# A mixture-of-experts layer feeding a recurrent network: first tokens loaded in two parts, the unit matrix behind them, and the filler matmuls dealt out anew

## The chip, the cores and the metric

One Trainium2 chip, all 8 cores. Each core works on 4 of the 32 sequences, and the cores exchange nothing. The metric is the device time of the slowest core in microseconds (us), as the median of several runs. TensorE is called PE here, VectorE DVE, ScalarE ACT, GpSimd POOL, SyncE SP.

## The reference

```python
# x: (32, 256, 256), cond: (32, 256)
# layer 0: a mixture of experts with one shared expert, added to x
shared = (silu(x @ sw1.T) * (x @ sw3.T)) @ sw2.T            # hidden 512
s = sigmoid(x @ router_w.T + (cond @ router_t_w.T)[:, None])  # 8 experts
idx = top_k(s + router_bias, 2)
gates = s[idx] / (sum(s[idx]) + 1e-9)                        # 0.5 each where the sum is <= 1e-9
routed = sum_e combine[e] * (gelu(x @ rw1[e].T) @ rw2[e].T)  # hidden 128 each
x = x + (shared + routed) / 3
# layer 1: a recurrent network over time, added to x; h starts as cond
h[t] = tanh(h[t-1] @ Wh + x[t] @ Wx + b)                     # 256 steps, 256 wide
out = x + h
```

## The kernel before, in words

Features lie on the partitions (256 features are two parts k = 0 and 1 of 128), tokens on the free axis. Time is cut into four chunks of 64 steps; a chunk of 4 sequences is 256 tokens, so a matmul of the layer 0 is 128x128 by 128x256. Layer 0 of a chunk is 28 units: T0 to T15 go up (T0 to T7 the shared expert's gate and value in turn, T8 to T15 the routed experts), D0 to D11 go down. From chunk 1 on a unit takes 6 matmuls of 256 columns: an operand is split into a rounded high part and the remainder (x_hi, x_lo, w_hi, w_lo), and three products are summed for each of two halves. In chunk 0 the units T0 to T3 and all D units are done whole, in f32.

The order of work on each engine is written out. Three lists, FIRST_PE, FIRST_ACT and FIRST_DVE, set the order up to the first recurrent step; each name is a step (T4 is an up unit, low0 the remainder of the first split weights, pick the making of a small table out of the unit matrix, time_bias the router's bias from cond). After them runs the loop over the recurrent steps t = 0 to 254. One step on PE is weights_low (4 matmuls) and weights_high (4 matmuls), which finish z of the next state; ACT then takes tanh of it twice (state_high L867, state_full L873), DVE takes the difference of the two (state_low L1143), and PE needs both for the next step. Behind weights_high PE gets fillers, up to its next wait: block matmuls of the next chunk's layer 0, and, once a chunk's layer 0 is whole, the 14 matmuls that put its input into the recurrent sums (2 of the bias b, then 12 of Wx, in the order: k = 0 with x1_hi and w_hi, x1_hi and w_lo, x1_lo and w_hi, two halves each, then the same for k = 1). When nothing is left, the fillers are idle matmuls on ones.

plan() deals the fillers out. RATE is 3 a step, one more in the first MORE_STEPS steps, one less in the steps of LOGIT_STEPS (0, 2, 4, 6, 8, 12, 16, 20), which carry a matmul of the later chunks' router logits instead. INPUT_RATE is how many of the 14 inputs go into one step; they count among the step's fillers. work_tables(), later_tables() and routing_steps() derive from these numbers the steps in which ACT and DVE do their part of each unit.

Loads come through two queues. SP's queue carries x of chunk 0 (256 KB), then the weights in 16 pieces (T0 128 KB, T1 128 KB, "T2 T3" 256 KB, "T4 T5" 256 KB, and so on), with x of the later chunks between them. ACT's queue carries small: cond, both router weights, router bias, expert ranks and the 128x128 unit matrix (EYE, columns 56 to 183), 92 KB together. PE starts with WARM_UPS = 9 matmuls on ones, which need no load.

## Time and profile before

| | |
|---|---|
| median of 3 runs | 225.06 us (224.94 to 226.55) |
| the profiled execution's own time | 224.54 us |
| its span on the slowest core (core 7) | 222.8 us |
| spans of the eight cores | 221.7 to 222.8 us |
| PE busy | 218.5 us (98%) |
| DVE busy, ACT busy | 118.7 us (53%), 104.0 us (47%) |
| first state (L873) on core 7 | 37.38 us after the span's start |

The span runs from the first instruction to the last on one core; the profiled execution's time has some 1.7 us more around it. PE's busy share says little here: the fillers keep it busy while a step waits for ACT and DVE, so what counts is the distance from one state to the next, and what stands ahead of the first state.

### The profile page before, as it was taken

How to read it: one execution, taken by the hardware profiler on the slowest of the kernel's cores; microseconds unless marked ns; L12 is line 12 of the kernel's file. 1: busy time of each engine (PE TensorE's matmuls, PEld its weight loads, DVE VectorE, ACT ScalarE, POOL GpSimd, SP SyncE). 2: the span in 40 equal slices, each digit the busy share in tenths (PEclk: the TensorE clock that was granted, in tenths of full speed). 3: DMA queues.
4: the chain of work that ended last, by engine and by line, in shares of the span. 5: the costliest groups of instructions: out<-in, count | busy, mean ns of one | idle time of the engine just before them, and what ended most of it. 6: DMA issues, size and time to landing. Idle time of an engine off the chain costs nothing.

```text
span 222.8 us, 7538 instructions; the slowest of 8 cores (221.7 to 222.8 us)
## 1 busy us (share of the span) xinstructions
PE 218.5 (98%) x3038; PEld 193.6 (87%) x3038; DVE 118.7 (53%) x519; ACT 104.0 (47%) x637; POOL 1.6 (1%) x11
## 2 busy tenths in 40 slices
PE   7998999999999999999999999999999999999996
PEld 6988898999888888888888898888898888888885
DVE  1597876576888655546654464566643222222221
ACT  3353531575666545456554454465543333333331
POOL 2000000000000000000000000000000000000000
PEclk9999999999999999999999999999999999999999
DMA  5996000050000140800000001000000010000010
GB/s 141 287 316 216 3 0 0 6 191 3 1 3 3 28 168 10 205 28 3 1 3 3 0 3 53 3 0 3 3 0 4 3 49 3 3 0 3 4 35 15
DMA packets 5143, 10.04 MB, mean 45 GB/s; under 512 B 834, under 2 KB 2292, under 8 KB 4724
## 3 DMA queue, kind: packets, MB, share of 16 engines
q1 hardware_dynamic: 4964, 9.47, 14.0%
q8 instruction: 24, 0.39, 0.7%
q10 hardware_dynamic: 144, 0.09, 0.2%
q14 instruction: 11, 0.09, 0.1%
HBM read 8.48 MB, written 1.07 MB: 43 GB/s over the span
## 4 chain that ended last, share of the span: by engine, by line
PE 91%; DVE 3%; DMA 3%; SPq 1%; issue 1%; ACT 0%
PE up L472 37%; PE rec L472 36%; PE acc L472 17%; DMA w_raw<-w_in 3%; DVE w_lo L930 1%; SPq L419 1%; DVE u L1061 1%; DVE hs_first L1072 0%; ACT w_hi L788 0%; PE spare L472 0%; DVE g L1061 0%; DVE gate_parts L1018 0%; SPq L415 0%; DVE x L1138 0%; DVE hit L979 0%
## 5 line engine op out<-in xcount | busy, mean ns | idle before, releaser
L1143 DVE TENSOR_TENSOR state_parts<-spare,state_parts 128x8 f16<-128x8 f32 x255 | 42.4, 166 | 89.1 <-ACT spare L873 86.8
L873 ACT ACTIVATE spare<-rec 128x8 f32<-128x8 f32 x256 | 41.7, 163 | 92.3 <-PE rec L472 92.2
L472 PE MATMUL rec<-state_parts,wh_hi 128*128 128x8 f16 (+1 forms) x1036 | 65.4, 169 | 0.2 <-ACT spare L873 0.2
L472 PE MATMUL rec<-state_parts,wh_lo 128*128 128x4 f16 x1020 | 64.5, 168 | 0.0
L472 PEld LDWEIGHTS rec<-state_parts,wh_lo 128*128 128x128 f16 x1020 | 42.5, 97 | 20.0
L867 ACT ACTIVATE state_parts<-rec 128x8 f16<-128x8 f32 x255 | 44.3, 174 | 7.7 <-PE rec L472 7.7
L472 PE MATMUL up<-ones 128*128 128x256 f32 x225 | 45.5, 307 | 0.0
L472 PEld LDWEIGHTS rec<-state_parts,wh_hi 128*128 128x128 f16 x1036 | 42.7, 96 | 0.5 <-issue 0.4
L472 PEld LDWEIGHTS up<-ones 128*128 128x128 f32 x225 | 31.5, 188 | 0.0
L472 PE MATMUL up<-x_hi,w_hi 128*128 128x256 f32 x120 | 30.7, 310 | 0.8 <-DVE g L1061 0.6
L472 PE MATMUL up<-x_hi,w_lo 128*128 128x256 f32 x120 | 30.2, 306 | 0.0
L472 PE MATMUL up<-x_lo,w_hi 128*128 128x256 f32 x120 | 28.1, 299 | 0.0
L472 PEld LDWEIGHTS up<-x_hi,w_hi 128*128 128x128 f32 x120 | 20.0, 189 | 1.8 <-DVE g L1061 0.8
L472 PEld LDWEIGHTS up<-x_hi,w_lo 128*128 128x128 f32 x120 | 19.6, 188 | 0.0
L472 PEld LDWEIGHTS up<-x_lo,w_hi 128*128 128x128 f32 x120 | 19.1, 189 | 0.0
L472 PE MATMUL acc<-hs_lo,w_hi 128*128 128x256 f32 x72 | 18.3, 309 | 0.0
L472 PE MATMUL acc<-hs_hi,w_hi 128*128 128x256 f32 x72 | 18.3, 306 | 0.0
L472 PE MATMUL acc<-hs_hi,w_lo 128*128 128x256 f32 x72 | 18.1, 307 | 0.0
L830 ACT ACTIVATE g<-up 128x256 f32<-128x256 f32 x32 | 12.5, 390 | 7.1 <-PE up L472 7.0
L1091 DVE TENSOR_TENSOR hs_lo<-hs,hs_hi 128x256 fp32r<-128x256 f32 x36 | 15.1, 421 | 0.3 <-issue 0.3
L838 ACT CAST hs_hi<-hs 128x256 fp32r<-128x256 f32 x36 | 14.7, 408 | 0.1
L1061 DVE SCALAR_TENSOR_TENSOR g<-g,up 128x256 f32<-128x256 f32 x32 | 13.1, 411 | 0.0
(105 smaller groups left out, 201.8 us busy)
## 6 DMA issues: line engine op xcount, KB each, us to landing
w_raw<-w_in SPq DMA_DIRECT2D x14, 256.0 KB, 8.4
gate_bc<-scratch SPq DMA_DIRECT2D x3, 1024.0 KB, 6.2
x<-x_in SPq DMA_DIRECT2D x4, 256.0 KB, 7.8
out<-x SPq DMA_DIRECT2D x6, 128.0 KB, 2.4
w_raw<-w_in SPq DMA_DIRECT2D x2, 128.0 KB, 3.6
small<-s_in SPq DMA_DIRECT2D x1, 256.0 KB, 9.4
out<-x SPq DMA_DIRECT2D x2, 96.0 KB, 1.9
small<-s_in ACTq DMA_DIRECT2D x1, 92.0 KB, 3.6
```

The lines of the kernel that those rows point to most:

```text
L419: sp.dma_start(w_raw[:, a:b], w_in[a * P:b * P].rearrange("(p n) -> p n", p=P)).then_inc(w_loaded[n], 16)
L472: return pe.matmul(dst, w, v, start=start, stop=stop, skip_group_check=True)
L830: ins = act.activation(g[b][:, :], up_bank(c, tile), ACT.Erf, scale=math.sqrt(0.5))
L838: act.copy(hs_hi[b % 6][:, :], hs[b % 4][:, :]).then_inc(hs_hi_done, 1)
L867: act.activation(high_part(t), z(t), ACT.Tanh, scale=1.0 / Z_SCALE).then_inc(h_hi_done, 1)
L873: act.activation(state(t), z(t), ACT.Tanh, scale=1.0 / Z_SCALE).then_inc(h_done, 1)
L930: dve.tensor_tensor(w_lo[:, a:b], w_raw[:, a:b], w_hi[:, a:b].bitcast(F32), ALU.subtract).then_inc(w_lo_done, 1)
L1061: dve.scalar_tensor_tensor(out=into[:, :], in0=g[b][:, :], scalar=1.0, in1=up_bank(c, tile), op0=ALU.add, op1=ALU.mult).then_inc(half_done, 1)
L1091: dve.tensor_tensor(hs_lo[b % 6][:, :], hs[b % 4][:, :], hs_hi[b % 6][:, :].bitcast(F32), ALU.subtract).then_inc(hs_lo_done, 1)
L1143: dve.tensor_tensor(low_part(t), state(t), high_part(t), ALU.subtract).then_inc(h_lo_done, 1)
```

## The change

Three parts. (1) x of chunk 0 comes as two loads of 128 KB, k = 0 ahead of the weights on SP's queue, k = 1 behind small on ACT's queue; small loses the unit matrix, which comes as a load of its own (64 KB) on SP's queue behind the piece "T6 T7"; who needs x waits for the half or for both, and who needs the unit matrix waits for it. (2) On PE time_bias stands between T0 and T1 instead of behind T1, and on DVE pick moves from ahead of time_bias to behind low3. (3) INPUT_RATE goes from 2 to 3 and MORE_STEPS from 8 to 2; with plan()'s rule adapted, an input step after the bias holds 3 inputs and nothing else.

```diff
--- before.py
+++ after.py
@@ -76,6 +76,7 @@
     _ends.append(_ends[-1] + len(_piece) * UNIT_COLS)
 PIECES = list(zip(_ends, _ends[1:])) + [(WX, W_COLS)]
 X_AFTER = (5, 7, 11)
+EYE_AFTER = 4
 
 
 def place(unit):
@@ -124,8 +125,9 @@
         for n in range(1, CHUNKS):
             whole, lagged = len(blocks[n]) == CHUNK_MMS, blocks[n] and blocks[n][-1] + INPUT_LAG <= t
             if whole and len(inputs[n]) < (BIAS_MMS + INPUT_MMS if lagged else BIAS_MMS):
-                inputs[n] += [t] * INPUT_RATE
-                free -= INPUT_RATE
+                taken = [t] * (min(INPUT_RATE, BIAS_MMS + INPUT_MMS - len(inputs[n])) if lagged else BIAS_MMS)
+                inputs[n] += taken
+                free -= len(taken)
         for _ in range(free):
             if len(blocks[c]) == CHUNK_MMS and c + 1 < CHUNKS:
                 c += 1
@@ -137,8 +139,8 @@
 
 
 
-RATE, INPUT_RATE = 3, 2
-MORE_STEPS = 8
+RATE, INPUT_RATE = 3, 3
+MORE_STEPS = 2
 BLOCK_STEPS, INPUT_STEPS, IDLE_STEPS = plan()
 
 
@@ -213,7 +215,7 @@
 
 
 FIRST_PE = (
-    "T0 T1 time_bias logits0 T2 T3 T4 T5 T6 T7 T8 T9 D0 D1 T10 T11 turn_gates0 D2 T12 T13 spread0 spread1 spread2 "
+    "T0 time_bias T1 logits0 T2 T3 T4 T5 T6 T7 T8 T9 D0 D1 T10 T11 turn_gates0 D2 T12 T13 spread0 spread1 spread2 "
     "D3 T14 T15 left4 spread3 left5 left6 logits1 left7 left8 left9 left10 left11 right4 right5 right6 "
     "right7 right8 start right9 right10 right11 inputs"
 ).split()
@@ -222,10 +224,10 @@
     "squash7 squash8 squash9 bias squash10 wh squash11 wx x1 split6 split7 scores1 split8 split9 split10"
 ).split()
 FIRST_DVE = (
-    "low_x0 half0 product0 cond pick time_bias first_route0 low0 first_route1 first_route2 first_route3 "
+    "low_x0 half0 product0 cond time_bias first_route0 low0 first_route1 first_route2 first_route3 "
     "first_route4 half1 first_route5 first_route6 product1 low1 first_route7 first_route8 half2 "
     "first_route9 first_route10 product2 low2 first_route11 first_route12 half3 first_route13 first_route14 "
-    "product3 low3 first_route15 first_route16 first_route17 first_route18 first_route19 first_route20 "
+    "product3 low3 pick first_route15 first_route16 first_route17 first_route18 first_route19 first_route20 "
     "first_route21 half4 low4 half5 split_gates low5 half6 half7 product4 product5 half8 product6 half9 product7 bias product8 "
     "half10 product9 half11 product10 product11 wh later_route0 later_route1 later_route2 later_route3 later_route4 later_route5 "
     "later_route6 later_route7 residual0 low_x1 later_route8 later_route9 later_route10 later_route11 later_route12 "
@@ -323,7 +325,9 @@
         small_loaded = sem("small_loaded")
         wh_loaded = sem("wh_loaded")
         b_loaded = sem("b_loaded")
-        x_loaded = [sem(f"x_loaded{c}") for c in range(CHUNKS)]
+        x_half_loaded = [sem(f"x_half_loaded{k}") for k in range(KT)]
+        x_loaded = [None] + [sem(f"x_loaded{c}") for c in range(1, CHUNKS)]
+        eye_loaded = sem("eye_loaded")
         w_loaded = [sem(f"w_loaded{i}") for i in range(len(PIECES))]
         comb_stored = sem("comb_stored")
         picks_made = sem("picks_made")
@@ -418,9 +422,12 @@
                 a, b = PIECES[n]
                 sp.dma_start(w_raw[:, a:b], w_in[a * P:b * P].rearrange("(p n) -> p n", p=P)).then_inc(w_loaded[n], 16)
 
-            load_x(0)
+
+            sp.dma_start(x[:, 0, 0], x_in[0, :, 0]).then_inc(x_half_loaded[0], 16)
             for n in range(len(PIECES)):
                 load_w(n)
+                if n == EYE_AFTER:
+                    sp.dma_start(small[:, EYE:WH], s_in[:, EYE:WH]).then_inc(eye_loaded, 16)
                 for c, after in enumerate(X_AFTER):
                     if n == after:
                         load_x(c + 1)
@@ -510,6 +517,7 @@
                 pe.wait_ge(router_step[i], ROUTER_OPS[i])
                 if i == 0:
 
+                    pe.wait_ge(eye_loaded, 16)
                     pe.wait_ge(t_bias_copied, 1)
                     for n in range(TILES_OF):
                         ins = pe.transpose(first_gates[0:LOW_ROW + EXPERTS, n * P:(n + 1) * P], gate_twice[:, n, :],
@@ -563,9 +571,9 @@
                 up_wait(0, i)
                 col = place(f"T{i}")
                 pe.wait_ge(w_loaded[piece_of(col)], 16)
-                if i == 0:
-                    pe.wait_ge(x_loaded[0], 16)
                 for k in range(KT):
+                    if i == 0:
+                        pe.wait_ge(x_half_loaded[k], 16)
                     ins = mm(up_bank(0, i), w_raw[:, col + k * P:col + (k + 1) * P], x[:, 0, k, :], k == 0, k == KT - 1)
                 ins.then_inc(up_done, 1)
 
@@ -797,7 +805,11 @@
                 act.activation(wh_hi[:, :], small[:, WH:WH + KT * DIM], ACT.Copy, scale=Z_SCALE).then_inc(wh_hi_done, 1)
 
             def split_x(c):
-                act.wait_ge(x_loaded[c], 16)
+                if c == 0:
+                    for k in range(KT):
+                        act.wait_ge(x_half_loaded[k], 16)
+                else:
+                    act.wait_ge(x_loaded[c], 16)
                 act.copy(x_hi[:, c], x[:, c]).then_inc(x_hi_done, 1)
 
             def part_x(n):
@@ -872,7 +884,8 @@
                     act.wait_ge(z_done, t)
                 act.activation(state(t), z(t), ACT.Tanh, scale=1.0 / Z_SCALE).then_inc(h_done, 1)
 
-            act.dma_start(small[:, 0:WH], s_in[:, 0:WH]).then_inc(small_loaded, 16)
+            act.dma_start(small[:, 0:EYE], s_in[:, 0:EYE]).then_inc(small_loaded, 16)
+            act.dma_start(x[:, 0, 1], x_in[0, :, 1]).then_inc(x_half_loaded[1], 16)
 
             act.wait_ge(probe_set, 1)
             act.activation(probe[:, :], probe[:, :], ACT.Sigmoid)
@@ -1027,7 +1040,7 @@
                 dve.tensor_copy(comb_t[i][:, :], turned_gates[i][0:(b - a) * EXPERTS, 0:P]).then_inc(comb_copied, 1)
 
             def make_picks():
-                dve.wait_ge(small_loaded, 16)
+                dve.wait_ge(eye_loaded, 16)
                 dve.wait_ge(picks_cleared, 1)
                 for row in (0, LOW_ROW):
                     rows = slice(row, row + EXPERTS)
```

PE, steps t = 2 to 4 of the loop, up to weights_high of step 5 (rec<-state_parts is the recurrent part, spare<-small,comb the turning of the gates, rec<-small,x a logit matmul, up<- the block matmuls). Before:

```order
L522 MATMUL spare<-small,comb 16x128
L472 MATMUL up<-x_hi,w_hi 128x256
L472 MATMUL up<-x_lo,w_hi 128x256 x2
L472 MATMUL rec<-small,x 128x8
L472 MATMUL rec<-state_parts,wh_lo 128x4 x4
L472 MATMUL rec<-state_parts,wh_hi 128x8 x4
L472 MATMUL up<-x_hi,w_lo 128x256 x2
L472 MATMUL up<-x_hi,w_hi 128x256 x2
L472 MATMUL rec<-state_parts,wh_lo 128x4 x4
L472 MATMUL rec<-state_parts,wh_hi 128x8 x4
L472 MATMUL up<-x_lo,w_hi 128x256 x2
L472 MATMUL up<-x_hi,w_lo 128x256
```

The same steps now:

```order
L530 MATMUL spare<-small,comb 16x128
L479 MATMUL up<-x_hi,w_hi 128x256
L479 MATMUL up<-x_lo,w_hi 128x256
L479 MATMUL rec<-small,x 128x8
L479 MATMUL rec<-state_parts,wh_lo 128x4 x4
L479 MATMUL rec<-state_parts,wh_hi 128x8 x4
L479 MATMUL up<-x_lo,w_hi 128x256
L479 MATMUL up<-x_hi,w_lo 128x256 x2
L479 MATMUL rec<-state_parts,wh_lo 128x4 x4
L479 MATMUL rec<-state_parts,wh_hi 128x8 x4
L479 MATMUL up<-x_hi,w_hi 128x256 x2
L479 MATMUL rec<-small,x 128x8
```

Each of the steps 2 to 7 has one block matmul less; from step 8 on a step has as many as before, and the block work of each chunk ends two steps later (chunk 1 at t = 55 instead of 53).

PE, the first two steps with Wx inputs of chunk 1 (t = 56 and 57 before, 58 and 59 now; rec<-x_hi,w_hi and the like are the inputs). Before:

```order
L472 MATMUL rec<-x_hi,w_hi 128x256 x2
L472 MATMUL up<-x_hi,w_lo 128x256
L472 MATMUL rec<-state_parts,wh_lo 128x4 x4
L472 MATMUL rec<-state_parts,wh_hi 128x8 x4
L472 MATMUL rec<-x_hi,w_lo 128x256 x2
L472 MATMUL up<-x_hi,w_lo 128x256
```

Now:

```order
L479 MATMUL rec<-x_hi,w_hi 128x256 x2
L479 MATMUL rec<-x_hi,w_lo 128x256
L479 MATMUL rec<-state_parts,wh_lo 128x4 x4
L479 MATMUL rec<-state_parts,wh_hi 128x8 x4
L479 MATMUL rec<-x_hi,w_lo 128x256
L479 MATMUL rec<-x_lo,w_hi 128x256 x2
```

Counted from the last block matmul of the chunk, the first matmul with x_lo comes one step earlier: it is now the second filler of the step behind the first inputs, and was the first filler of the step after that.

DVE ahead of the loop, around the place of pick. Before, pick stood behind cond_s<-small and ahead of t_bias<-rec, the fifth row of the engine; now it stands here:

```order
L943 TENSOR_TENSOR w_lo<-w_raw,w_hi 128x512
L1047 CAST pick<-small 8x8 x2
L1007 TENSOR_REDUCE den<-comb 128x2
L1010 SCALAR_TENSOR_TENSOR mask<-den,mask 128x16
L1013 TENSOR_SCALAR den<-den 128x2
L1015 RECIPROCAL den<-den 128x2
L1017 TENSOR_TENSOR comb<-comb,den 128x16
L1026 SCALAR_TENSOR_TENSOR gate_twice<-mask,comb 128x2x8 x2
L1074 SCALAR_TENSOR_TENSOR g<-g,up 128x256
```

Everything behind pick in this piece, the half step (L1074, L1061 before) that frees a bank for PE among it, has two instructions more ahead of it.

## Rows read from the trace of the kernel before

**Rows 1.** The page: span, and the shares of the chain that ended last

```profile
span 222.8 us, 7538 instructions; the slowest of 8 cores (221.7 to 222.8 us)
PE 91%; DVE 3%; DMA 3%; SPq 1%; issue 1%; ACT 0%
```

**Rows 2.** That chain in order of time, core 7: start us, us, what

```profile
2.59 6.42 DMA w_raw<-w_in
...
9.04 0.63 ACT w_hi L788
...
9.69 0.69 DVE w_lo L930
...
17.86 1.42 PE up L472 x12
```

**Rows 3.** Timeline, core 7: start us, us, engine line op out<-in, count, [idle before <-releaser]

```profile
4.72 2.65 PEld L472 LDWEIGHTS up<-x,w_raw 128*128 128x128 f32 x8
...
7.95 0.97 PEld L472 LDWEIGHTS spare<-small,x 128*128 128x128 f32 x8
...
8.30 0.34 DVE L1034 CAST pick<-small 8x8 fp32r<-8x8 f32 x2
...
9.05 0.17 DVE L973 TENSOR_TENSOR logit<-spare,t_bias 128x16 f32<-128x16 f32 x1 [0.21 <-PE spare L472]
...
17.58 0.41 DVE L1061 SCALAR_TENSOR_TENSOR g<-g,up 128x256 f32<-128x256 f32 x1
...
18.30 0.31 PEld L472 LDWEIGHTS up<-x_hi,w_hi 128*128 128x128 f32 x2
...
37.38 0.17 ACT L873 ACTIVATE spare<-rec 128x8 f32<-128x8 f32 x1
```

**Rows 4.** Timeline, core 5: its first split remainder and its first state

```profile
8.69 0.68 DVE L930 TENSOR_TENSOR w_lo<-w_raw,w_hi 128x512 fp32r<-128x512 f32 x1
...
36.37 0.17 ACT L873 ACTIVATE spare<-rec 128x8 f32<-128x8 f32 x1
```

**Rows 5.** Timeline, core 0: its T1 and its first split remainder

```profile
6.88 0.73 PEld L472 LDWEIGHTS up<-x,w_raw 128*128 128x128 f32 x4 [0.87 <-DMA w_raw<-w_in]
...
9.38 0.68 DVE L930 TENSOR_TENSOR w_lo<-w_raw,w_hi 128x512 fp32r<-128x512 f32 x1
```

**Rows 6.** Stretches of core 7: us, busy (count) by engine, PEclk, DMA share, GB/s

```profile
4.00:6.00 2.00, 2.00 (x7) 1.53 (x6) 0.69 (x1) 0.62 (x1) 0.40 (x1) 1.00 0.88 176
6.00:8.00 2.00, 2.00 (x12) 1.78 (x10) 0.53 (x2) 0.38 (x1) 0.00 (x0) 1.00 1.07 287
```

**Rows 7.** Timeline of ACT, core 7: states 3, 4, 9, 10, 12 and 21

```profile
40.30 0.16 ACT L873 ACTIVATE spare<-rec 128x8 f32<-128x8 f32 x1 [0.53 <-PE rec L472]
41.11 0.16 ACT L873 ACTIVATE spare<-rec 128x8 f32<-128x8 f32 x1 [0.56 <-PE rec L472]
...
44.98 0.16 ACT L873 ACTIVATE spare<-rec 128x8 f32<-128x8 f32 x1 [0.25 <-PE rec L472]
45.70 0.16 ACT L873 ACTIVATE spare<-rec 128x8 f32<-128x8 f32 x1 [0.17 <-PE rec L472]
...
47.15 0.16 ACT L873 ACTIVATE spare<-rec 128x8 f32<-128x8 f32 x1 [0.20 <-PE rec L472]
...
53.54 0.16 ACT L873 ACTIVATE spare<-rec 128x8 f32<-128x8 f32 x1 [0.17 <-PE rec L472]
```

**Rows 8.** Timeline, core 7: the first inputs of chunk 1, t = 56 and 57

```profile
78.65 0.41 ACT L844 CAST x_hi<-x 128x256 fp32r<-128x256 f32 x1
...
79.17 0.30 PEld L472 LDWEIGHTS rec<-x_hi,w_hi 128*128 128x128 f32 x2
...
79.51 0.41 DVE L1110 TENSOR_TENSOR x_lo<-x,x_hi 128x256 fp32r<-128x256 f32 x1
...
79.83 0.30 PEld L472 LDWEIGHTS rec<-x_hi,w_lo 128*128 128x128 f32 x2
```

**Rows 9.** Timeline, core 6: its T0 and T1, behind a wait of PE

```profile
5.25 1.59 PEld L472 LDWEIGHTS up<-x,w_raw 128*128 128x128 f32 x8 [0.62 <-DMA w_raw<-w_in]
```

## The prediction

> **What bounds the kernel now.** I read the page first. The chain that ended last is PE for 91% of the span, with 3% each for DVE and loads [rows 1], so the time is a chain of recurrent steps on PE with a prelude in which loads and DVE take turns with PE. The other views are read for these two pieces.
>
> The prelude: the chain in order of time shows on core 7 one load of 6.42 us that ends at 9.01, a split on ACT at 9.04 and its remainder on DVE at 9.69 [rows 2]. By the order of SP's issues that load, the fourth behind x, is the piece "T4 T5". How much the start of that remainder (low0) decides is seen by two cores: from it to the first state pass 37.38 - 9.69 = 27.69 us on core 7 and 36.37 - 8.69 = 27.68 us on core 5 [rows 3, 4]. So whatever moves low0 on the slowest core moves the end by the same amount, and whatever happens on PE ahead of low0 counts only if it moves low0. On core 0 low0 stood at 9.38, behind a T1 that had waited 0.87 us for its weights [rows 5]: there PE's own order decides, not "T4 T5".
>
> The loop: between states 12 and 21 a step takes (53.54 - 47.15) / 9 = 0.71 us [rows 7]. These steps carry three fillers, of which one is sometimes a logit matmul. The distance from state j to state j + 1 holds the fillers of step t = j - 1, since they lie between weights_high of t and of t + 1. So states 3 to 9 show t = 2 to 7, and they are 44.98 - 40.30 = 4.68 us apart, 0.78 a step [rows 7].
>
> **The change, part by part.**
>
> *Fourth matmuls.* Steps 2 to 7 lose one filler each. Step 8, with two block matmuls and a logit, takes 45.70 - 44.98 = 0.72 [rows 7], as the steady step does within the rounding; that is the form which steps 2, 4 and 6 now get, and 3, 5 and 7 get the steady form. Below 0.71 the step is held by ACT and DVE, so a fifth or sixth of the filler's price is not paid back: a block matmul takes 1.42 / 12 = 0.118 [rows 2], the gain is 4.68 - 6 x 0.71 = 0.42, or 0.07 a step. Step 2 also turns gates on PE and takes 41.11 - 40.30 = 0.81 [rows 7]; 0.81 - 0.118 = 0.69 lies under the floor, so it too comes down to 0.71. If it did not, it would keep its 0.10. **-0.42**, ends -0.32 and -0.42. The idle matmuls at the other end become six fewer as well, and this is worth nothing, because steps with three idle matmuls are at the floor already.
>
> *What the plan's shift does to DVE.* States 10 to 12 take 47.15 - 45.70 = 1.45, that is 0.03 over two steady steps [rows 7]; in step 9 DVE has both a product and a remainder of 256 columns, and state_low stands behind them. The new plan has no such pair that early. The same pair in steps 32, 93 and 154 moves to 34, 95 and 156 and stays. **-0.03**, ends 0 and -0.03.
>
> *Three inputs a step.* In each chunk from the second on, the first x1_lo matmul is now the second filler of its step. The rows of chunk 1 give its timing: low_x1 on DVE runs 79.51 to 79.92, the fillers of the step behind it begin at 79.83, so the second one would begin at 79.83 + 0.118 = 79.95 [rows 2, 8]. If the hand-over takes 0.02, as from ACT's split to DVE's remainder (9.04 + 0.63 to 9.69 [rows 2]), it is in time; if it takes 0.11, as from x1_hi (78.65 + 0.41) to the input that waited for it at 79.17 [rows 8], it comes at 80.03, 0.08 late. A step has 0.118 - 0.07 = 0.05 to spare, so at most 0.03 is left a chunk, 0.09 in three. The wait for x1_hi itself stays: it is the first input, three steps behind the last block matmul, as before. What is late next would be weights_low of the next state. **+0.05**, ends 0 and +0.09.
>
> *Loads.* Ahead of "T4 T5" stand 64 KB less: the unit matrix now comes behind "T6 T7". Between 6 and 8 us core 7 moved 287 GB/s, between 4 and 6 us 176 [rows 6]: 65.5 KB are 0.23 us by the one and 0.37 by the other. I take 0.23, since most of "T4 T5" flows after 6 us. low0 cannot gain more than 0.47: it also stands behind the logit step, which ends at 9.05 + 0.17 = 9.22 [rows 3], and PE's order up to the logits has the same length as before. The other end: two loads from two queues in shorter rows could as well delay the piece; no row prices that, and I bound it by the distance between the low0 of cores 0 and 7, 9.69 - 9.38 = 0.31 [rows 3, 5]. **-0.23**, ends -0.47 and +0.31.
>
> Here it matters whether queues share. On SP's own queue 128 KB less stand ahead of "T4 T5" (x's second half has gone to ACT's queue), which at 287 GB/s would be 0.46 us; in both queues together it is the 64 KB. The 16 DMA engines were busy for 0.88 and 1.07 of these stretches [rows 6], which speaks for counting both. The Trainium skill, page "DMA: Bandwidth & Descriptors", section "Issuing engines are not separate DMA queues", says that loads started by different engines run on the same 16 DMA engines and interleave, and that this saves only issue time. By that rule the term is 0.23, and without it 0.46; the trace's busy share agrees with it.
>
> *x earlier.* T0 on core 7 starts at 4.72 [rows 3] directly behind the warm-ups, with no wait in its row; a half of x that comes earlier has nothing to release there. ACT's additional issue lies ahead of work that waits for x anyway. **0**, with the second half's delay as a rival below.
>
> *time_bias between T0 and T1.* The PE work up to the logits is the same in another order. On core 0 it fills part of T1's wait of 0.87 [rows 5]; on core 7, where low0 waits for the load, it moves nothing. **0**.
>
> *pick.* Its 0.34 us at 8.30 lay ahead of a DVE wait of 0.21 for the logits at 9.05 [rows 3], so its absence there gains nothing while the load decides. Behind low3 it delays the half step of 17.58 by 0.34: that then ends at 17.58 + 0.41 + 0.34 = 18.33. PE's next up unit, which needs the bank it frees, loaded weights at 18.30 [rows 3], without a wait, and PE is the chain there [rows 2]. So PE is held by 0.03 plus a hand-over, 0.14 at most by the 0.11 above. The unit matrix itself is long there. **+0.08**, ends 0 and +0.14.
>
> **Sum:** -0.42 - 0.03 + 0.05 - 0.23 + 0.08 = -0.55 us. Against the profiled execution's own 224.54 us this is 223.99. The median of the runs is 0.52 above that execution, and the measured result will again be a median, so I forecast 225.06 - 0.55 = **224.5 us**. The terms' ends together: -0.42 - 0.03 + 0 - 0.47 + 0 = -0.92 (224.1), and -0.32 + 0 + 0.09 + 0.31 + 0.14 = +0.22 (225.3).
>
> **Rivals.**
>
> *The loads bring nothing on the slowest core.* Which core is slowest depends on how its loads land: low0 lies at 8.69, 9.38 and 9.69 on cores 5, 0 and 7 [rows 3 to 5], so 0.23 can vanish in that scatter. Then -0.32: 224.7 us.
>
> *The loads bring all they can.* low0 at the logits' limit of 9.22 on core 7, and core 0 relieved by time_bias: -0.42 - 0.03 + 0.05 - 0.47 + 0.08 = -0.79, 224.3 us.
>
> *The loop does not gain.* Steps 2 to 7 are long for another reason than their fourth filler, such as the gates or chunk 1's first units. Then only -0.23 + 0.13 = -0.10 is left, 225.0 us. Against it: step 8 is short at once [rows 7].
>
> *Slower: the second half of x holds T0.* It is issued behind small on ACT's queue. If it lands after T0's first two passes, PE stands still in the middle of T0. Core 7 needed 2.65 us for the eight passes of T0 and T1 [rows 3], core 6 only 1.59 [rows 9]; the clock column reads 1.00, the 2.4 GHz level, from 4 to 8 us on core 7 [rows 6], but some of its passes took twice as long as core 6's. If the wait kept PE at that slow pace through the rest, T0 and T1 would take 2 x 1.59 = 3.18 instead of 2.65, the logits 0.97 more [rows 3], and time_bias about half of that, 0.49 (an estimate from the logits' row, with half their matmuls): 9.05 + 0.53 + 0.97 + 0.49 = 11.04 for the logit step, low0 at about 11.2, 1.5 us later than 9.69. With -0.32 from the rest that is +1.2, 226.3 us. It decides from a landing of about 4.72 + 2 x 2.65 / 8 = 5.4 us on, and the result is slower than now once low0 comes later than 9.69 + 0.32 = 10.0. Against it: core 6's PE stood still for 0.62 us just ahead of T0 and was the faster one [rows 9].
>
> **Chances.** Forecast 0.55, loads nothing 0.2, loads all 0.12, loop nothing 0.08, slower 0.05. About 1% (2.25 us) is what a measurement of this kernel can tell from no change; no case reaches it, so within 1% gets 0.95, and for what I have not seen faster gets 0.02 and slower 0.03. The range takes in the first four cases with the ends of the loads and some scatter of the runs' median: 223.8 to 225.4.
>
> **What would show it.** States 3 to 9 at 4.26 us; low0 on the slowest core near 9.5 and 27.8 us from there to the first state (0.08 for pick); no new wait of PE at the second filler of steps 59, 120 and 181; T0 at 4.72 with no wait for x. The prediction is wrong if low0 moves later, if T0 waits in its middle, or if those input steps grow by more than 0.03 each.

## The result, and the profile after

The changed kernel took 224.56 us in the median of 22 runs (224.29 to 225.30); the kernel before, on the same chip, 225.07. The ratio is 0.9967, 95% interval 0.9954 to 0.9980. Forecast were 224.5 us. Executions in which cores of a die ran at a lower clock, or which took over 1.5% longer than the shortest of their kernel, are left out of every ratio and every median of the table below; of the last two kernels below too few are left for a ratio, so only their traces speak, and the profile of "both halves on SP" comes from an execution of 228.16 us that is left out in this way.

The page of the changed kernel (span, shares of the chain that ended last) answers to [rows 1]. Lines have moved: L472 is now L479 (matmuls), L867 and L873 are L879 and L885 (the two passes of a state), L930 is L943 (split remainder), L1061 is L1074, L1034 is L1047:

```profile
span 222.9 us, 7529 instructions; the slowest of 8 cores (221.6 to 222.9 us)
DMA packets 5431, 10.04 MB, mean 45 GB/s; under 512 B 994, under 2 KB 2708, under 8 KB 5012
PE 91%; DVE 3%; DMA 3%; SPq 1%; issue 1%; ACT 0%
```

The span is no shorter than before, 222.9 against 222.8; one execution does not show a gain of 0.2 to 0.3%. The eight cores' mean in this profile is 222.24, in that of before 222.25. So the steps must be read one by one. First the chain in order of time on core 0, the slowest now (start us, us, what), which answers to [rows 2]:

```profile
2.62 6.52 DMA w_raw<-w_in
9.16 0.63 ACT w_hi L796
9.81 0.69 DVE w_lo L943
```

Still one load, its split and its remainder low0: the load took 6.52 us where it took 6.42, and low0 stands at 9.81 where it stood at 9.69 on the slowest core of before. In this execution nothing of the -0.23 for the loads is seen. Now the loop: ACT's timeline on core 0, states 3, 4, 9, 10 and 12, against [rows 7]:

```profile
40.56 0.16 ACT L885 ACTIVATE spare<-rec 128x8 f32<-128x8 f32 x1 [0.53 <-PE rec L479]
41.27 0.16 ACT L885 ACTIVATE spare<-rec 128x8 f32<-128x8 f32 x1 [0.47 <-PE rec L479]
...
44.81 0.16 ACT L885 ACTIVATE spare<-rec 128x8 f32<-128x8 f32 x1 [0.17 <-PE rec L479]
45.52 0.16 ACT L885 ACTIVATE spare<-rec 128x8 f32<-128x8 f32 x1 [0.17 <-PE rec L479]
...
46.95 0.16 ACT L885 ACTIVATE spare<-rec 128x8 f32<-128x8 f32 x1 [0.47 <-PE rec L479]
```

States 3 to 9 are 44.81 - 40.56 = 4.25 apart instead of 4.68, six steps of 0.71; the step that also turns the gates fell from 0.81 to 0.71. States 9 to 12 fell from 2.17 to 2.14. Behind these the trace of before had one more loss, which the prediction had not seen. DVE's timeline of the kernel before, core 7, around t = 80:

```profile
96.32 0.42 DVE L1091 TENSOR_TENSOR hs_lo<-hs,hs_hi 128x256 fp32r<-128x256 f32 x1 [0.27 <-issue]
...
96.66 0.16 DVE L1143 TENSOR_TENSOR state_parts<-spare,state_parts 128x8 f16<-128x8 f32 x1
```

DVE stood 0.27 us with nothing that the profile names, so a remainder began late, state_low had to wait behind it until 96.66, and the next state came 0.06 late. In the changed kernel this step is at the floor.

The prelude, core 0, timeline of T0 to the first state:

```profile
5.33 1.36 PEld L479 LDWEIGHTS up<-x,w_raw 128*128 128x128 f32 x4 [0.70 <-DMA w_raw<-w_in]
...
5.56 0.62 ACT L813 CAST x_hi<-x 128x512 fp32r<-128x512 f32 x1 [2.39 <-DMA x<-x_in]
...
7.45 0.73 PEld L479 LDWEIGHTS up<-x,w_raw 128*128 128x128 f32 x4
...
9.41 0.17 DVE L986 TENSOR_TENSOR logit<-spare,t_bias 128x16 f32<-128x16 f32 x1
...
18.09 0.42 DVE L1074 SCALAR_TENSOR_TENSOR g<-g,up 128x256 f32<-128x256 f32 x1
...
18.56 0.30 PEld L479 LDWEIGHTS up<-x_hi,w_hi 128*128 128x128 f32 x2
...
37.64 0.17 ACT L885 ACTIVATE spare<-rec 128x8 f32<-128x8 f32 x1
```

From low0 to the first state it is now 37.64 - 9.81 = 27.83, against 27.69 in [rows 3]. The place is the one that was named: counted from low0, the half step began at 17.58 - 9.69 = 7.89 and now at 18.09 - 9.81 = 8.28, and PE's up unit loaded weights at 8.61 and now at 8.75, so PE was held by 0.14.

### The profile page after: what moved, and what is told of

It reads as the page before. It is cut to its first block, busy times and chain, and to the rows that moved or that the text cites. A ratio compares the mean times of both kernels' runs of the same rounds, so it can differ in the third digit from the quotient of the medians.

```text
span 222.9 us, 7529 instructions; the slowest of 8 cores (221.6 to 222.9 us)
## 1 busy us (share of the span) xinstructions
PE 218.4 (98%) x3032; PEld 193.0 (87%) x3032; DVE 119.0 (53%) x519; ACT 103.9 (47%) x637; POOL 1.6 (1%) x11
## 2 busy tenths in 40 slices
DMA packets 5431, 10.04 MB, mean 45 GB/s; under 512 B 994, under 2 KB 2708, under 8 KB 5012
## 4 chain that ended last, share of the span: by engine, by line
PE 91%; DVE 3%; DMA 3%; SPq 1%; issue 1%; ACT 0%
PE up L479 37%; PE rec L479 36%; PE acc L479 17%; DMA w_raw<-w_in 3%; DVE w_lo L943 1%; SPq L423 1%; DVE u L1074 1%; DVE hs_first L1085 0%; ACT w_hi L796 0%; PE spare L479 0%; DVE g L1074 0%; DVE gate_parts L1031 0%; SPq L426 0%; DVE x L1151 0%; DVE hit L992 0%
## 5 line engine op out<-in xcount | busy, mean ns | idle before, releaser
L885 ACT ACTIVATE spare<-rec 128x8 f32<-128x8 f32 x256 | 41.5, 162 | 92.5 <-PE rec L479 92.5
L479 PE MATMUL rec<-state_parts,wh_hi 128*128 128x8 f16 (+1 forms) x1036 | 65.5, 169 | 0.2 <-ACT spare L885 0.2
L479 PE MATMUL rec<-state_parts,wh_lo 128*128 128x4 f16 x1020 | 64.5, 168 | 0.0
L479 PEld LDWEIGHTS rec<-state_parts,wh_lo 128*128 128x128 f16 x1020 | 42.2, 96 | 19.9
L879 ACT ACTIVATE state_parts<-rec 128x8 f16<-128x8 f32 x255 | 44.1, 173 | 7.7 <-PE rec L479 7.7
L479 PE MATMUL up<-ones 128*128 128x256 f32 x219 | 43.8, 308 | 0.0
L479 PEld LDWEIGHTS rec<-state_parts,wh_hi 128*128 128x128 f16 x1036 | 42.7, 96 | 0.5 <-issue 0.4
L479 PE MATMUL up<-x_hi,w_hi 128*128 128x256 f32 x120 | 30.9, 311 | 0.8 <-DVE g L1074 0.6
L479 PEld LDWEIGHTS up<-ones 128*128 128x128 f32 x219 | 30.4, 188 | 0.0
L479 PE MATMUL up<-x_hi,w_lo 128*128 128x256 f32 x120 | 29.9, 305 | 0.0
L479 PE MATMUL up<-x_lo,w_hi 128*128 128x256 f32 x120 | 28.2, 301 | 0.0
L479 PEld LDWEIGHTS up<-x_hi,w_hi 128*128 128x128 f32 x120 | 20.0, 189 | 1.7 <-DVE g L1074 0.8
L479 PEld LDWEIGHTS up<-x_hi,w_lo 128*128 128x128 f32 x120 | 19.5, 188 | 0.0
L479 PEld LDWEIGHTS up<-x_lo,w_hi 128*128 128x128 f32 x120 | 19.0, 189 | 0.0
L479 PE MATMUL acc<-hs_lo,w_hi 128*128 128x256 f32 x72 | 18.6, 310 | 0.0
L479 PE MATMUL acc<-hs_hi,w_hi 128*128 128x256 f32 x72 | 18.4, 307 | 0.0
L479 PE MATMUL acc<-hs_hi,w_lo 128*128 128x256 f32 x72 | 18.0, 306 | 0.0
L1074 DVE SCALAR_TENSOR_TENSOR g<-g,up 128x256 f32<-128x256 f32 x32 | 13.1, 412 | 0.0
```

The costliest lines, as they stand in the source:

```text
L479: return pe.matmul(dst, w, v, start=start, stop=stop, skip_group_check=True)
L879: act.activation(high_part(t), z(t), ACT.Tanh, scale=1.0 / Z_SCALE).then_inc(h_hi_done, 1)
L885: act.activation(state(t), z(t), ACT.Tanh, scale=1.0 / Z_SCALE).then_inc(h_done, 1)
L1074: dve.scalar_tensor_tensor(out=into[:, :], in0=g[b][:, :], scalar=1.0, in1=up_bank(c, tile), op0=ALU.add, op1=ALU.mult).then_inc(half_done, 1)
```

## Experiments

Three chips were used; every kernel is compared with the kernel before on the same chip, where that took 224.77, 225.04 and 224.53 us. The first chip had the dealing alone, the loads alone, pick later and x whole; the second had the change again, both halves on SP and the two rows below that; the third x whole for the second time and the last row. "Mean of cores" is the mean span of the eight cores, in the median of the runs, less that of the kernel before; it is less moved by one late core than the time is. The last two columns come from each kernel's profile, as means over eight cores.

| kernel | median us | ratio (95%) | mean of cores | low0 at | low0 to first state |
|---|---|---|---|---|---|
| before | 224.5 to 225.1 | 1 | 0 | 9.26 | 27.69 |
| dealing alone | 224.09 | 0.9973 (0.9953 to 0.9992) | -0.57 | 9.35 | 27.69 |
| loads, pick, time_bias alone | 224.74 | 0.9991 (0.9975 to 1.0007) | +0.03 | 9.24 | 27.85 |
| the change again | 224.44 | 0.9971 (0.9958 to 0.9984) | -0.46 | 9.25 | 27.86 |
| pick later | 224.09 | 0.9965 (0.9948 to 0.9982) | -0.56 | 9.27 | 27.69 |
| x whole | 224.18 | 0.9970 (0.9954 to 0.9985) | -0.44 | 9.02 | 27.82 |
| x whole, second time | 224.23 | 0.9987 (0.9973 to 1.0001) | -0.47 | 9.21 | 27.80 |
| both halves on SP | 226.10 | 1.0031 (1.0008 to 1.0054) | -0.06 | 10.14 | 28.19 |
| x whole, pick later | 224.53 | 0.9978 (0.9960 to 0.9996) | -0.54 | 9.41 | 27.69 |
| the same, inputs reordered | 224.53 | 0.9981 (0.9961 to 1.0001) | -0.58 | 9.61 | 27.73 |
| change, pick later, inputs reordered | 223.98 | 0.9980 (0.9961 to 1.0000) | -0.63 | 9.26 | 27.68 |

### The dealing of fillers alone

```diff
 # the kernel before, with plan()'s rule of the change and
-RATE, INPUT_RATE = 3, 2
-MORE_STEPS = 8
+RATE, INPUT_RATE = 3, 3
+MORE_STEPS = 2
```

> The kernel before with the new dealing of fillers alone (three inputs a step, a fourth matmul in steps 0 and 1 only); loads, time_bias and pick as before. Theory A (the loop makes the gain, the start gives some of it back): states 3 to 9 4.26 us apart instead of 4.68, 0.03 less between states 9 and 12, about 0.04 more in steps 120 and 181, from low0 to the first state 27.69 us as before; the whole 0.4 us below before and about 0.1 to 0.2 us below the whole change. Theory B (the loads bring part of the gain by making the late executions rarer): 0.3 to 0.4 below before in the single execution, but the run times scatter as widely as those of before, and the median is above that of the whole change.

Measured: ratio 0.9973 (0.9953 to 0.9992). ACT's timeline on core 0, the first state and states 3 and 9:

```profile
37.31 0.17 ACT L874 ACTIVATE spare<-rec 128x8 f32<-128x8 f32 x1
...
40.23 0.16 ACT L874 ACTIVATE spare<-rec 128x8 f32<-128x8 f32 x1 [0.53 <-PE rec L473]
...
44.48 0.16 ACT L874 ACTIVATE spare<-rec 128x8 f32<-128x8 f32 x1 [0.17 <-PE rec L473]
```

44.48 - 40.23 = 4.25: the loop's gain is there whole without any change to the loads. From the first state to the last, the eight cores' mean is 182.31 us, against 182.70 before. The ratio of the whole change on another chip is 0.9971, so nearly all of the measured gain belongs to this part.

### The loads, pick and time_bias alone

```diff
 # the change, with plan()'s rule of before and
-RATE, INPUT_RATE = 3, 3
-MORE_STEPS = 2
+RATE, INPUT_RATE = 3, 2
+MORE_STEPS = 8
```

> The whole change without the new dealing of fillers (inputs two a step, a fourth matmul in steps 0 to 7); loads in parts, time_bias and pick as in the change. Theory A: no gain; 27.83 us from low0 to the first state, 0.14 more than before, low0 on the slowest core between 9.5 and 9.9, the whole 0.1 to 0.3 us slower than before. Theory B: the single execution no faster, but the runs scatter less (nine of the 22 runs of before lay above 225.3, one of the 22 of the change), and the median is 0.1 to 0.4 below that of before.

Measured: ratio 0.9991 (0.9975 to 1.0007), mean of cores +0.03; low0 at 9.24 in the mean, as before (9.26), and the 27.85 behind it 0.16 longer. pick's loss came, and with it taken out the mean of cores leaves some -0.1 for the loads. On the slowest core the interval (-0.56 to +0.16 us) is too wide to tell -0.23 from nothing. Why 64 KB less ahead of "T4 T5" bring so little can be read in what the DMA engines moved, though these rows show a lower rate and not that it is the cause. Core 3 of the kernel before, two stretches (us, busy by engine, PEclk, DMA share, GB/s):

```profile
0.00:7.00 7.00, 5.86 (x16) 4.71 (x17) 0.69 (x1) 2.44 (x4) 1.58 (x11) 1.00 0.72 169
7.00:10.00 3.00, 3.00 (x22) 2.79 (x21) 2.43 (x10) 1.15 (x4) 0.00 (x0) 1.00 0.85 256
```

The same of the changed kernel:

```profile
0.00:7.00 7.00, 5.86 (x16) 4.67 (x16) 0.69 (x1) 2.10 (x3) 1.58 (x11) 1.00 0.63 127
7.00:10.00 3.00, 3.00 (x20) 2.79 (x21) 1.53 (x6) 1.12 (x3) 0.00 (x0) 1.00 0.88 262
```

This is the core with the largest difference. The mean of the eight such rows up to 7 us is 160, 161, 157 and 161 GB/s in four profiles with the loads of before, and 145, 145, 153, 152 and 151 in five with those of the change. On one and the same chip it is 161 against 153 and 152: 8 GB/s over 7 us are 56 KB that have not come yet, nearly the 64 KB that had been taken out of the way. How near depends on where one stops counting: up to 8 us it is 179 against 167 and 166, 99 KB, and from 7 to 10 us, where core 3 shows 256 and 262, the mean of the cores on that chip is 294 against 266 and 266.

### pick later still

```diff
-    "product3 low3 pick first_route15 ..."
-    "... half5 split_gates low5 ..."
+    "product3 low3 first_route15 ..."
+    "... half5 pick split_gates low5 ..."
```

> The whole change with pick moved on, to the place just ahead of split_gates, where DVE waits for PE. Theory (pick behind low3 holds the half step that frees a bank for PE): from low0 to the first state 27.69 us instead of 27.83, the whole 0.14 us below the whole change. Rival (the 0.14 comes from elsewhere, such as the later end of x): 27.8 us stays.

Measured: ratio 0.9965 (0.9948 to 0.9982). Core 0, timeline of DVE and ACT, low0 and the first state:

```profile
9.42 0.68 DVE L943 TENSOR_TENSOR w_lo<-w_raw,w_hi 128x512 fp32r<-128x512 f32 x1
...
37.10 0.17 ACT L885 ACTIVATE spare<-rec 128x8 f32<-128x8 f32 x1
```

27.68: the 0.14 is back. pick's place behind low3 is what cost it.

### x in one load, twice

```diff
-sp.dma_start(x[:, 0, 0], x_in[0, :, 0]).then_inc(x_half_loaded[0], 16)
+sp.dma_start(x[:, 0], x_in[0]).then_inc(x_half_loaded[0], 16)
...
-act.dma_start(x[:, 0, 1], x_in[0, :, 1]).then_inc(x_half_loaded[1], 16)
```

The unit matrix stays behind "T6 T7", so that the 64 KB are out of the way and x is not cut.

> The whole change, but x of the first chunk comes whole and first on SP's queue; small on ACT's queue stays without the unit matrix, which stays behind T6 T7. Theory A (the second half of x, behind small on the other queue, is what holds T0 and the early loads back): x_hi starts near 4.2 to 4.8 as before instead of 4.7 to 5.9, low0 comes 0.1 to 0.3 earlier than in the whole change, and the whole is 0.1 to 0.3 us below it. Rival (the loads' rate is set by something else, the scatter of all cores' loads): x_hi earlier, but low0 unchanged within 0.1, and the time the same.

> The change, but x in one load ahead of the weights on SP, the unit matrix still behind T6 T7. Theory A (loads scatter, no order of them has a better mean): 224.2 to 224.7, no different from the change. Theory B (cutting x costs what the shorter queue gains): x_hi at 3.4 to 4.8, low0 at 8.6 to 9.3 on all cores, 0.3 below the change: 224.2, ratio 0.9965.

Measured: 0.9970 (0.9954 to 0.9985) on one chip, 0.9987 (0.9973 to 1.0001) on another. x's split begins at 3.92 and 4.06 in the mean, with x cut at 5.17 (4.39 before). Core 0 of the first, timeline:

```profile
4.57 0.62 ACT L812 CAST x_hi<-x 128x512 fp32r<-128x512 f32 x1 [1.88 <-DMA x<-x_in]
...
9.02 0.69 DVE L941 TENSOR_TENSOR w_lo<-w_raw,w_hi 128x512 fp32r<-128x512 f32 x1 [0.45 <-ACT w_hi L796]
```

Here low0 was early on all cores, 8.60 to 9.22, which spoke for the cut as the loss. The second run took that back: 8.72 to 9.72, and the mean of cores is 0.47 below before, as with the change (0.46). Up to 7 us the two profiles show 160 and 156 GB/s, but 144 and 139 in the two kernels further below that also load x whole, on the chip where the change itself had 145. In these four kernels, whose loads are the same, low0 goes with the rate: at 160, 156, 144 and 139 GB/s it lies at 9.02, 9.21, 9.41 and 9.61 in the mean. So the rate differs by more from one profile to another than by the cut, and the cut's own share in the lost rate is not settled. What is settled is that x lands about 1.1 us later in the change.

### Both halves on SP's queue

```diff
-sp.dma_start(x[:, 0, 0], x_in[0, :, 0]).then_inc(x_half_loaded[0], 16)
+for k in range(KT):
+    sp.dma_start(x[:, 0, k], x_in[0, :, k]).then_inc(x_half_loaded[k], 16)
...
-act.dma_start(x[:, 0, 1], x_in[0, :, 1]).then_inc(x_half_loaded[1], 16)
```

> The whole change, but both halves of x go ahead of the weights on SP's queue, one behind the other; the rest as in the change. Theory A (the other queue is at fault: the second half of x stands behind small and beside the weights there): x_hi starts at 4.0 to 4.8, low0 of the slowest core near 9.2 as with x whole, the time equal to that of x whole, 0.3 to 0.4 us below the whole change. Theory B (the cut itself is at fault, 256 rows of 1 KB instead of 128 of 2 KB): the early loads stay slow, low0 of the slowest core 9.5 to 9.9, the time equal to that of the whole change.

Measured: 1.0031 (1.0008 to 1.0054), 0.3% slower; neither theory had this. x's split is early (4.02), so the second half is late in the change because it comes on ACT's queue behind small. Whether the queue or small ahead of it is at fault was not tried. But the weights behind are late on some cores. Core 3, timeline of T0, the logits and low0:

```profile
6.53 0.73 PEld L480 LDWEIGHTS up<-x,w_raw 128*128 128x128 f32 x4 [1.98 <-DMA w_raw<-w_in]
...
9.31 2.04 PEld L480 LDWEIGHTS spare<-small,x 128*128 128x128 f32 x8
...
11.58 0.68 DVE L943 TENSOR_TENSOR w_lo<-w_raw,w_hi 128x512 fp32r<-128x512 f32 x1
```

and its stretches (PE, PEld, DVE, ACT and POOL busy, PEclk, DMA share, GB/s):

```profile
4.00:6.00 2.00, 0.99 (x4) 0.46 (x2) 0.69 (x1) 0.62 (x1) 0.39 (x1) 1.00 0.76 74
6.00:8.00 2.00, 1.47 (x9) 1.36 (x9) 0.00 (x0) 0.30 (x1) 0.00 (x0) 0.96 0.98 308
8.00:10.00 2.00, 2.00 (x7) 1.64 (x7) 0.42 (x1) 0.70 (x2) 0.00 (x0) 0.50 0.90 245
...
14.00:16.00 2.00, 2.00 (x14) 1.88 (x13) 1.44 (x6) 0.60 (x3) 0.00 (x0) 0.83 1.02 279
16.00:18.00 2.00, 2.00 (x19) 2.00 (x19) 1.93 (x9) 1.46 (x4) 0.00 (x0) 1.00 0.96 327
```

PE's weight loads stood for 1.98 us ahead of T0, and T0 itself then ran fast, in 0.73. From about 8 to 14 us the granted clock was 0.50, the 1.2 GHz level, and the logits took 2.04 us where they took 0.97 [rows 3]. Core 0 did the same behind a wait of 1.58 ahead of T1. On these two cores low0 came at 11.58 and 12.06, and 29.3 us passed from it to the first state in place of 27.8.

A stand of this length does not bring the low clock by itself. Core 1 of the same execution, T0 and a later stretch:

```profile
6.50 0.73 PEld L480 LDWEIGHTS up<-x,w_raw 128*128 128x128 f32 x4 [2.06 <-DMA w_raw<-w_in]
...
8.00:10.00 2.00, 2.00 (x14) 1.87 (x15) 1.22 (x6) 0.69 (x3) 0.00 (x0) 1.00 0.99 255
```

and core 6 of the dealing alone, T1 and the same stretch:

```profile
7.41 0.73 PEld L473 LDWEIGHTS up<-x,w_raw 128*128 128x128 f32 x4 [2.13 <-DMA w_raw<-w_in]
...
8.00:10.00 2.00, 2.00 (x17) 1.92 (x16) 1.07 (x7) 0.62 (x1) 0.00 (x0) 1.00 0.96 284
```

Both stood longer and stayed at 1.00. What else the fall needs was not tried.

What happened here has the outline of the rival on the slower side (a stall in the prelude, low0 late by 2 us, PE slow), with the weights' landing in the place of x's, but another course: T0 was fast and the granted clock fell behind it. The price was another one too: in this execution core 0 took 226.4 us, 3.6 more than the slowest core of the kernel before [rows 1]. That the median of 226.10 lies near the 226.3 worked out for the rival is chance. The executions form groups: 224.6 and 225.0, then five from 226.1 to 226.3 with all clocks at 0.997 or above and a core 1 to 2 us behind the mean, then five from 228.2 to 229.1.

### Corrections put together

```diff
 # x whole, pick later: both edits above
 # inputs reordered, in addition:
-k, part, m = n // (3 * KT), n // KT % 3, n % KT
+(k, part), m = INPUT_ORDER[n // KT], n % KT
+INPUT_ORDER = ((0, 0), (0, 1), (1, 0), (0, 2), (1, 1), (1, 2))
```

> x whole on SP's queue and pick ahead of split_gates, the rest as in the change. If the two gains are of different pieces of the chain they add: low0 of the slowest core near 9.2, 27.69 us from there to the first state, 0.14 below x whole, near 0.8 us below before.

> As x whole with pick ahead of split_gates, and the Wx inputs in another order: the two x1_hi inputs of k = 1 with w_hi come ahead of the two x1_lo inputs of k = 0. Theory (steps 120 and 181 grow because x1_lo comes just too late for the second filler): the 0.04 to 0.05 of steps 120 and 181 go, steps 59 and 58 stay, 0.09 below the kernel with x whole and pick late. Rival (the wait is for x1_hi or for the bank): these steps keep their excess.

Measured: 0.9978 (0.9960 to 0.9996) and 0.9981 (0.9961 to 1.0001), neither below the change, which had 0.9971 on the same chip:

> The whole change once more, unaltered, beside the other kernels of this group on one chip. Expected 0.5 us below before; low0 of the slowest core between 9.6 and 10.0, 27.83 us from there to the first state.

The terms are there: 27.69 us from low0 to the first state, and with the inputs reordered no loss at steps 120 and 181. But in several executions one core's first loads land late. The reordered kernel's core 3, timeline:

```profile
9.97 1.59 PEld L480 LDWEIGHTS up<-x,w_raw 128*128 128x128 f32 x8 [0.74 <-DMA w_raw<-w_in]
...
11.24 0.69 DVE L942 TENSOR_TENSOR w_lo<-w_raw,w_hi 128x512 fp32r<-128x512 f32 x1 [1.69 <-ACT w_hi L797]
```

T2 waited for its weights and low0 came 2 us late on this core (its span is 223.9 us, those of the others 221.4 to 222.7). Core 5 was late too, with low0 at 10.38. The mean of cores gained 0.54 and 0.58, the slowest core did not. That x in one load does this more often than x in halves is not shown; the kernel before does it too.

### The change with pick later and the inputs reordered, and its counterparts

```diff
 # pick_order: the change, with the edits of pick and of INPUT_ORDER
 # loop_order: the kernel before, with the new dealing and INPUT_ORDER
 # inputs_only: the kernel before, with plan()'s rule of the change and
-RATE, INPUT_RATE = 3, 2
+RATE, INPUT_RATE = 3, 3
```

> The change with two corrections on top: pick stands ahead of split_gates on DVE instead of behind low3, and the inputs of a chunk are multiplied in the order k0 x1_hi·w_hi, k0 x1_hi·w_lo, k1 x1_hi·w_hi, k0 x1_lo·w_hi, k1 x1_hi·w_lo, k1 x1_lo·w_hi. Theory A (terms on PE's path add up, loads scatter around the same mean): low0 to first state 27.69 us instead of 27.82 (-0.13); steps 120 and 181 without their 0.04 to 0.05 each (-0.09), the 0.09 at step 58 stays; 0.2 below the change, 224.3 when the change is 224.5, about 0.75 below the kernel before, ratio 0.9967 or lower. Theory B (the early loads' landing on the slowest core swallows such terms, as it did where x came whole): the same terms in the trace, but the median no lower than the change's, 224.4 to 224.7, ratio 0.997 to 0.9985.

> The kernel before (its loads, its pick and its time_bias) with the new dealing of the fillers and the same order of inputs. Theory A: states 3 to 9 at 4.26 us, steps 120 and 181 at the floor, low0 to first state 27.69; against the kernel before -0.43 - 0.03 - 0.05 = -0.51 in the loop and nothing elsewhere: 224.5 when it is 225.0, ratio 0.9977 in the middle. Theory B (the loads part is worth something on the slowest core): 0.2 or more above the kernel with the change's loads and the same two corrections, though that one is 0.13 off for no other reason than pick.

> The kernel before with three inputs a step, and with its eight first steps of four fillers. If the loss in the steps with the second filler belongs to three inputs a step alone, steps 118 and 179 (120 and 181 of the change, two steps earlier with the old dealing) show 0.04 to 0.05 over the floor, and step 80's 0.06 stays where it is or goes with the order of inputs; states 3 to 9 stay at 4.69. If it belongs to the shift of two steps, neither is there. One look; the time should lie within 0.2 of the kernel before.

The input step of chunk 2, core 0 of the changed kernel, timeline:

```profile
124.22 0.42 DVE L1123 TENSOR_TENSOR x_lo<-x,x_hi 128x256 fp32r<-128x256 f32 x1
...
124.48 0.19 PEld L479 LDWEIGHTS rec<-x_hi,w_lo 128*128 128x128 f32 x1
...
124.70 0.30 PEld L479 LDWEIGHTS rec<-x_lo,w_hi 128*128 128x128 f32 x2
...
125.44 0.16 ACT L885 ACTIVATE spare<-rec 128x8 f32<-128x8 f32 x1 [0.51 <-PE rec L479]
```

and core 0 of the change with pick later and the inputs reordered:

```profile
123.06 0.42 DVE L1124 TENSOR_TENSOR x_lo<-x,x_hi 128x256 fp32r<-128x256 f32 x1
...
123.32 0.19 PEld L480 LDWEIGHTS rec<-x_hi,w_lo 128*128 128x128 f32 x1
...
123.42 0.31 PEld L480 LDWEIGHTS rec<-x_hi,w_hi 128*128 128x128 f32 x2
...
124.23 0.16 ACT L886 ACTIVATE spare<-rec 128x8 f32<-128x8 f32 x1 [0.46 <-PE rec L480]
```

In the change the second filler began 124.70 - 124.48 = 0.22 behind the first, 0.06 after the remainder's end (124.22 + 0.42); reordered, where it needs no remainder, 0.10 behind it. The state behind is 1.22 and 1.17 after the remainder's start: 0.05 lost and won back. With three inputs alone and the old first steps, core 3 (ACT's timeline; granted clock 0.998) shows the same loss two steps earlier, between states 119 and 120:

```profile
122.52 0.16 ACT L874 ACTIVATE spare<-rec 128x8 f32<-128x8 f32 x1 [0.20 <-PE rec L473]
...
123.28 0.16 ACT L874 ACTIVATE spare<-rec 128x8 f32<-128x8 f32 x1 [0.51 <-PE rec L473]
```

0.76 instead of 0.71. So the loss belongs to three inputs a step. On the six cores of this kernel that ran at full clock, states 3 to 9 are 4.69 apart, as before, so the gain there belongs to MORE_STEPS alone. DVE's 0.06 at step 80 is still there in this kernel and in the one with the loads alone, and gone in every kernel with two first steps of four fillers: it went with the shift of the plan. Why DVE stood there was not tried.

The kernel with both corrections took 223.98 us, ratio 0.9980 (0.9961 to 1.0000), mean of cores -0.63, the lowest of all. Against the change's -0.46 on another chip this is 0.17, near the expected 0.2, but the ratio does not show it: its interval holds the change's ratio. Whether it beats the change is open; that it is no slower than x whole on the same chip (224.23) is all that the times say. Of the kernel before only eight executions are in this ratio. The counterpart without the change's loads shows the loop's terms (182.14 us from the first state to the last, against 182.07), and its low0 lies at 9.11 to 10.73, late on one core as described; two of its executions at full clock took 224.84 and 226.01 us, too few to tell what the loads are worth.

## Why the prediction was right, and where its steps were off

The time was right, 224.56 us against 224.5, and so was the expectation that the gain stays within 1%. The part that makes the gain, the fourth matmuls, was right as a mechanism. That the sum came out to 0.06 us is in part luck, since a term that was too large, one that was too small and one that was not seen offset each other.

Three of the prediction's own signs of being wrong came. The latest low0 moved later (9.81 against 9.69; 9.47 to 9.98 in the other four profiles with the change's loads), T0 waited in its middle on one core, and two of the input steps grew by more than 0.03. Each is answered at its term:

*Fourth matmuls, -0.42.* Right in place and size: 4.69 to 4.26 in the mean of the cores, in each kernel with the new dealing. The kernel with three inputs alone, where they stay, shows that it is they. *The DVE pair, -0.03*: the size was right; that the pair is the cause was not tried apart. *Not foreseen:* the 0.06 gained at step 80.

*Three inputs a step, +0.05 (0 to 0.09).* The mechanism was right, the size at the upper end: 0.04 to 0.05 in chunks 2 and 3, about 0.09. That is more than the 0.03 a chunk that was taken as the most, and the total holds only because chunk 1 lost nothing. The hand-over took 0.06, between the 0.02 and the 0.11 that were read from the trace, but the prediction took chunk 1's timing for all three, where the remainder ends 0.03 ahead of the second filler (79.92 and 79.95). In chunk 2 of the changed kernel it ended at 124.64 (124.22 + 0.42), 0.06 behind the 124.58 at which the second filler could have begun (124.48 and the 0.10 of the kernel with the inputs reordered). Chunk 1's step 58 waits 0.09 for x1_hi in every kernel, as before; that this wait spares the next one is read from the order, and was not tried.

*Loads, -0.23 (-0.47 to +0.31).* **The term that was mis-sized.** low0 lay at 9.24, 9.25, 9.26, 9.27 and 9.35 in the mean of the cores in five profiles with the change's loads, at 9.26, 9.35, 9.38 and 9.67 in four with those of before; the last two have one core each at 10.45 and 10.73. Without such cores the two groups differ by less than 0.1 in the mean. The step that failed is the division of 64 KB by a rate read from the kernel before. The rate did not stay: up to 7 us 56 KB less were moved, and the 8 KB that are left of the 64 would be 0.03 us at the same 287 GB/s [rows 6]. That this is why low0 did not move is argued from the rows; no run holds the rate and moves the unit matrix alone. The page of the profile shows where to look first. Kernel before (the changed kernel's row stands above):

```profile
DMA packets 5143, 10.04 MB, mean 45 GB/s; under 512 B 834, under 2 KB 2292, under 8 KB 4724
```

The same bytes go in 288 more packets, and 416 more of them are under 2 KB. In the change ACT's queue carried 156 KB in place of 92, and the rate up to 7 us was lower and not higher. The Trainium skill, page "DMA: Bandwidth & Descriptors", section "Issuing engines are not separate DMA queues", says that loads started by different engines run on the same 16 DMA engines and interleave; these rows agree. But the term of the prediction counted bytes alone. The rival "the loads bring nothing on the slowest core", with its 0.2, was nearer to what the traces show than the forecast.

*x earlier, 0.* It came later by 0.8 us, and T0 on core 0 began with only one half there: the second landed at 5.56, 0.23 after T0's start and behind the 5.4 from which the slower rival was to decide. T0's four passes took 1.36 us, where core 0 of the kernel before took 1.09. On core 7 T0 did wait in its middle, the only one of 40 cores in the five profiles with the change's loads:

```profile
5.40 0.30 PEld L479 LDWEIGHTS up<-x,w_raw 128*128 128x128 f32 x2 [0.77 <-DMA w_raw<-w_in]
5.87 0.30 PEld L479 LDWEIGHTS up<-x,w_raw 128*128 128x128 f32 x2 [0.17 <-DMA x<-x_in]
```

The wait was 0.17, and low0 still came first on this core, at 8.80. On core 0 PE did not stay slow: T1 took 0.73. And PE's logits were ready 0.23 before low0 (9.41 + 0.17 against 9.81), so the load still decided. What was wrong in that rival is the condition that T0 carries its pace on. Where PE stood for 1.58 and 1.98 us, with both halves on SP, it became slow in another way and at another price, as told there.

*time_bias, 0.* No row contradicts it, and it was not tried apart. *pick, +0.08 (0 to 0.14).* Right in place, and at its upper end, 0.14: the half step began 0.39 later, not 0.34.

The terms as they were measured, -0.43 - 0.03 - 0.06 + 0.09 + 0.14, sum to -0.29, and with up to -0.1 for the loads to -0.4 at most; the sum of the prediction was -0.55. The medians differ by 0.51, and by the interval of the ratio the gain lies between 0.45 and 1.04. So the number came out nearer than its steps, and some 0.1 us or more of the gain has no term. The difference is not settled. A single profile cannot settle it: from the first state to the last the changed kernel takes 182.38 us in the mean of the cores, 0.32 less than before (182.70), and 0.42 less in its second profile, while the cores of the first lie between 182.15 and 182.75, the difference spread evenly over the steps. The dealing alone shows a surplus too (-0.57 in the mean of cores, where this stretch of its trace explains -0.39).

The runs of before also have a longer tail. In 7 of 72 executions of the kernel before at full clock, on three chips, one core was over 1 us behind the mean of the cores; with the change's loads it was 2 of 67, the 22 of the result among them. Beyond these, one of pick later took 227.84 us, with one core 3.6 us behind the mean at a granted clock of 0.985, the value that cores 0 and 3 show with both halves on SP; so the change's loads are not free of such executions. A rarer tail would be a gain on the slowest core that no single profile shows; 7 against 2 is too few to call it shown.

## What to carry to other kernels

A filler that makes a step longer than its floor is worth its price less what the step has to spare, and that can be read from a neighbouring step which lacks it; this term came out to 0.01 us. Bytes taken out of the way of a load were not worth their number over the old rate here: price what the new cut does to the rate of the whole first stretch, and compare means over cores and several profiles, since the landing of the first loads scatters by a microsecond between the cores of one execution. Where three steps look alike, read the timing of each, as one may be saved by another wait ahead of it.

## What was not expected of the hardware

- Up to 7 us the cores' DMA engines moved 157 to 161 GB/s in the mean with the loads of before, 145 to 153 with those of the change, at the same 10.04 MB in all. x cut in two on SP's queue alone gave 132, and x in one load 139 to 160.
- Behind stands of PE of 1.58 and 1.98 us at the start, on two cores, the granted clock was 0.50 for about 6 us although PE was busy all the time from 10 us on and on one of them from 8 us on. Behind stands of 2.06 us (core 1 of the same execution) and 2.13 us (core 6 of the dealing alone) it stayed at 1.00. So the length of the stand alone does not decide it; what does is open.
- DVE stood for 0.27 us with no releaser in one step of 255, in the same step on every core, and two steps' shift of the plan took it away.
